# Low halves of queries and keys on VectorE from PSUM, 32 more blocks of P added by GpSimd

**Profiler page.** One profiled execution on the slowest core, in us unless ns is written; L12 is line 12 of the kernel. 1 busy time (PEld: TensorE's weight loads), 2 busy tenths in 40 slices (PEclk: granted clock), 3 DMA queues, 4 the chain that ended last, 5 costly groups with the idle time before them and its releaser, 6 DMA issues.

```text
span 2250.2 us, 39421 instructions
## 1 busy us (share of the span) xinstructions
PE 2147.6 (95%) x13332; PEld 879.0 (39%) x13332; DVE 1668.2 (74%) x4596; ACT 1432.3 (64%) x3014; POOL 1785.5 (79%) x1216
## 2 busy tenths in 40 slices
PE   4899999999999999999999999999999999999996
PEld 2344433433444343343344444343334444434322
DVE  6788788775487878688367877787728787777776
ACT  5566666567666665667755666657676566665564
POOL 3369799798767988979965989978996697997852
PEclk9899999999999999999999999999999999999998
DMA  7213221122232223012132412213114231211101
GB/s 210 70 40 92 54 62 47 42 54 53 67 91 65 71 63 75 27 47 56 41 84 78 100 34 74 64 29 77 30 44 103 58 84 52 73 47 44 34 1 38
DMA packets 236116, 139.34 MB, mean 62 GB/s; under 512 B 159018, under 2 KB 208394, under 8 KB 235914
## 3 DMA queue, kind: packets, MB, share of 16 engines
q1 hardware_dynamic: 235622, 136.76, 24.3%
q10 hardware_dynamic: 292, 0.07, 0.0%
HBM read 39.69 MB, written 16.78 MB: 25 GB/s over the span
## 4 chain that ended last, share of the span: by engine, by line
PE 55%; issue 15%; POOL 11%; DVE 8%; ACT 5%; DMA 4%; SPq 2%; ACTq 0%; POOLq 0%; DVEq 0%
PE acc L1440 9%; PE acc L1424 9%; PE acc L1412 9%; POOL P L935 9%; PE acc L1386 8%; PE acc L1387 7%; PE acc L1388 7%; PE acc L1455 4%; ACT P L1067 3%; DVE acc L1168 2%; DVE MP L1172 2%; PE acc L1428 2%; DMA MROW<-MHL 1%; POOL XP L918 1%; POOL QKL L923 1%
## 5 line engine op out<-in xcount | busy, mean ns | idle before, releaser
L935 POOL TENSOR_TENSOR P<-P 128x1024 f32<-128x1024 f32 (+2 forms) x680 | 1322.8, 1972 | 98.4 <-PE acc L1440 48.9
L1067 ACT ACTIVATE P<-acc 128x512 f32<-128x512 f32 (+2 forms) x1920 | 917.2, 547 | 445.9 <-PE acc L1424 211.9
L1172 DVE TENSOR_REDUCE MP<-acc 128x1 f32<-128x512 f32 (+1 forms) x1088 | 718.4, 678 | 139.8 <-PE acc L1412 136.9
L1412 PE MATMUL acc<-KST,QST 96*128 96x512 f16 (+10 forms) x2112 | 589.9, 333 | 19.8 <-DVE MP L1172 7.4
L1424 PE MATMUL acc<-QST,KST 98*128 98x512 f16 (+2 forms) x1920 | 582.6, 354 | 23.9 <-ACT P L1067 9.1
L1168 DVE CUSTOM_DVE_ANT_0 acc<-acc,CB 128x96 f32<-128x96 f32 (+7 forms) x1024 | 449.9, 454 | 200.2 <-PE acc L1412 197.5
L1440 PE MATMUL acc<-P,V 128*32 128x512 f32 (+2 forms) x3840 | 433.0, 545 | 2.6 <-ACT P L1067 1.6
L1412 PEld LDWEIGHTS acc<-KST,QST 96*128 96x128 f16 x2112 | 190.2, 97 | 369.4 <-DVE MP L1172 68.4
L1424 PEld LDWEIGHTS acc<-QST,KST 98*128 98x128 f16 x1920 | 182.2, 97 | 287.3 <-ACT P L1067 70.5
L923 POOL TENSOR_TENSOR QKL<-SC,QKH 128x384 f16<-128x384 f32 (+1 forms) x128 | 133.2, 1040 | 125.1 <-ACT QKH L1027 124.9
L911 POOL TENSOR_TENSOR RR<-RR,NHALF 128x1 f32<-128x1 f32 (+1 forms) x211 | 122.7, 586 | 89.1 <-DVE RR L1113 61.8
(11 more groups left out here) (143 smaller groups left out, 2414.6 us busy)
## 6 DMA issues: line engine op xcount, KB each, us to landing
QST<-QKH SPq DMA_DIRECT2D x128, 128.0 KB, 3.2
XR<-in_L_attn_x_dram SPq DMA_DIRECT2D x60, 256.0 KB, 2.8
out_dram<-XR SPq DMA_DIRECT2D x60, 256.0 KB, 2.3
KST<-QKH SPq DMA_DIRECT2D x128, 96.0 KB, 2.7
XB<-in_L_attn_x_dram SPq DMA_DIRECT2D x48, 252.0 KB
QST<-QKL SPq DMA_DIRECT2D x64, 128.0 KB, 3.3
KST<-QKL SPq DMA_DIRECT2D x64, 96.0 KB, 2.7
XB<-in_L_attn_x_dram SPq DMA_DIRECT2D x20, 256.0 KB, 3.2
```

The costliest lines, as they stand in the source:

```text
L935: e.tensor_tensor(P[:, acc, h, t0:512], P[:, acc, h, t0:512], P[:, buf, h, t0:512], ALU.add).then_inc(g_s, 1)
L1067: e.activation(P[:, p_buf[u, g, sb_], a, t0:512], bank(*step)[:, t0:512], ACT.Exp, scale=factor).then_inc(a_e, 1)
L1172: e.tensor_reduce(maxima(u, g)[:, r, a, ci:ci + 1], bank(*s)[:, 0:n], AX.X, ALU.max).then_inc(v_m, 1)
L1412: i = e.matmul(bank(*s)[:, 0:n], QST[0:96, h, 128 * r:128 * r + 128], KST[0:96, h, c0:c0 + n], start=True, stop=True)
```

**Timings so far.**

| | before |
|---|---|
| median of 3 runs (range) | 2252.56 us (2250.91 to 2253.05) |
| profiled execution, its time / its span | 2251.94 us / 2250.2 us |
| PE (TensorE matmul) busy | 2147.6 us (95%), x13332 |
| POOL (GpSimd) busy | 1785.5 us (79%), x1216 |
| DVE (VectorE) busy | 1668.2 us (74%), x4596 |
| ACT (ScalarE) busy | 1432.3 us (64%), x3014 |
| chain that ended last | PE 55%; issue 15%; POOL 11%; DVE 8%; ACT 5%; DMA 4% |

**Task.**

```python
h = _layernorm(x)
q, k, v = heads(h @ Wq + bq), heads(h @ Wk + bk), heads(h @ Wv + bv)
att = jnp.einsum('bhtd,bhsd->bhts', q, k) * (1.0 / math.sqrt(D))
att = jnp.where(mask == 0, -jnp.inf, att)      # causal, and cols % 4 != 3
att = jax.nn.softmax(att, axis=-1)
y = jnp.einsum('bhts,bhsd->bhtd', att, v)
x = x + _layernorm(y @ Wp + bp)
idx = jnp.argmax(jax.nn.log_softmax(logits) + gumbel)
x = x + _layernorm(_layernorm(x) @ W[idx] + b[idx])
```

**Patch.** q and k: one ScalarE instruction scales the bank of PSUM in place; the high half is made from the bank (for q in two instructions, which put queries into the order that one of the scaling instructions made before); VectorE makes the low half from the bank (again two instructions for q), and the bank is held until then. The buffer SC[2] is gone. GpSimd has no work on q and k any more. ONPE goes from (0, 4, 6, 7) to (0, 4, 7, 8): block 6 of units j=2 and block 7 of units j=3 go from TensorE's ones-matmuls to GpSimd's additions, 16 + 16 blocks in all. Durations in the scheduler's model follow, and sets become ordered dictionaries there, so every engine's order is made anew.

```diff
     MOST = {"psX": 2, "psW": 2, "psP": 4, "psM": 3, "psS": 4, "psO": 2, "psU": 2, "psH": 2}
-    TURNS = {"open": 1, "SC2": 1, "QKH": 2, "XP0": 1, "XP1": 1, "XTF": 2, "MHL": 1, "MROW": 1,
+    TURNS = {"open": 1, "QKH": 2, "XP0": 1, "XP1": 1, "XTF": 2, "MHL": 1, "MROW": 1,
...
-    ONPE = (0, 4, 6, 7)
+    ONPE = (0, 4, 7, 8)
...
     def emptying(self, job):
 
-        return ("dve", "join", 1 if job[0] == "p" else 3, *job[1:]) if job[0] in "pf" else ("act", "evac", job)
+        if job[0] == "v":
+            return "act", "evac", job
+        return ("dve", "join", 1 if job[0] == "p" else 3, *job[1:]) if job[0] in "pf" else ("dve", "rest", job)
...
-        self.add("act", rank, ns, ("evac", job), [("pe", "proj", job, 3)],
-                 [("SC2", ("gp", "rest", job))] if job[0] in "qk" else [])
+        self.add("act", rank, ns, ("evac", job), [("pe", "proj", job, 3)])
...
-                self.project(job, at, n, 575 if which == "k" else 890,
+                self.project(job, at, n, 555 if which == "k" else 662,
                              turned + used + [("dve", "wlow", 0 if which == "q" else 1, mt)])
-                add("act", at, 420 if which == "k" else 540, ("high", job), [("act", "evac", job)], [("QKH", ("sp", "spread", job))])
-                add("gp", at, 870 if which == "k" else 1110, ("rest", job), [("act", "high", job)])
-                add("sp", at, 1950, ("spread", job), [("gp", "rest", job)])
+                add("act", at, 420 if which == "k" else 620, ("high", job), [("act", "evac", job)], [("QKH", ("sp", "spread", job))])
+                add("dve", at, 475 if which == "k" else 680, ("rest", job), [("act", "high", job)])
+                add("sp", at, 1950, ("spread", job), [("dve", "rest", job)])
...
+        def parts(t, job):
+
+            i = q_slot[job] % 2
+            if job[0] == "k":
+                return [(t[:, i, 0:384].rearrange("p (g f) -> p g f", f=3), slice(0, 384))]
+            v4 = t[:, i, :].rearrange("p (g f) -> p g f", f=4)
+            return [(v4[:, :, 0:3], slice(0, 384)), (v4[:, :, 3:4], slice(384, 512))]
...
-                    sp.wait_ge(g_q, GP["rest", s[1]])
+                    sp.wait_ge(v_q, DV["rest", s[1]])
...
-                elif kind == "rest":
-                    job = s[1]
-                    i, n = q_slot[job] % 2, 384 if job[0] == "k" else 512
-                    gp.wait_ge(a_h, AC["high", job])
-                    e.tensor_tensor(QKL[:, i, 0:n], SC[:, 2, 0:n], QKH[:, i, 0:n], ALU.subtract).then_inc(g_q, 1)
...
                         which, n = int(name == "k"), 384 if name == "k" else 512
-                        at = q_slot[job]
-                        if at:
-                            ac.wait_ge(g_q, GP["rest", q_job[at - 1]])
-                        if which:
-                            e.activation(SC[:, 2, 0:n], ps[:, 0:n], ACT.Identity, bias=BIS[:, 1, i:i + 1],
-                                         scale=CO[:, 1:2]).then_inc(a_q, 1)
-                        else:
-                            v4 = SC[:, 2, :].rearrange("p (g f) -> p g f", f=4)
-                            e.activation(v4[:, :, 0:3], ps[:, 0:384].rearrange("p (g f) -> p g f", f=3), ACT.Identity,
-                                         bias=BIS[:, 0, i:i + 1], scale=CO[:, 0:1]).then_inc(a_q, 1)
-                            e.activation(v4[:, :, 3:4], ps[:, 384:512].rearrange("p (g f) -> p g f", f=1), ACT.Identity,
-                                         bias=BIS[:, 0, i:i + 1], scale=CO[:, 0:1]).then_inc(a_q, 1)
+                        e.activation(ps[:, 0:n], ps[:, 0:n], ACT.Identity, bias=BIS[:, which, i:i + 1],
+                                     scale=CO[:, which:which + 1]).then_inc(a_q, 1)
...
-                    at, n = q_slot[job], 384 if job[0] == "k" else 512
+                    at = q_slot[job]
                     ac.wait_ge(a_q, AC["evac", job])
                     if at > 1:
                         was, wu, wm = q_job[at - 2]
                         ac.wait_ge(d_qk[was][wm], 48 * (wu + 1))
-                    e.activation(QKH[:, at % 2, 0:n], SC[:, 2, 0:n], ACT.Copy).then_inc(a_h, 1)
+                    for o, c in parts(QKH, job):
+                        e.activation(o, bank("proj", job, 0)[:, c].rearrange("p (g f) -> p g f", f=o.shape[2]), ACT.Copy
+                                     ).then_inc(a_h, 1)
...
+                elif kind == "rest":
+                    job = s[1]
+                    dv.wait_ge(a_h, AC["high", job])
+                    for (o, c), (high, _) in zip(parts(QKL, job), parts(QKH, job)):
+                        e.tensor_tensor(o, bank("proj", job, 0)[:, c].rearrange("p (g f) -> p g f", f=o.shape[2]), high,
+                                        ALU.subtract).then_inc(v_q, 1)
```

More of the change, by code:

```diff
@@ L144, in __init__ @@
         for key, (_, _, needs, _) in self.steps.items():
-            for n in set(needs):
+            for n in dict.fromkeys(needs):
                 self.users[n].append(key)
@@ L401, in run @@
     def run(self):
-        left = {key: len(set(step[2])) for key, step in self.steps.items()}
+        left = {key: len(dict.fromkeys(step[2])) for key, step in self.steps.items()}
         lists = {e: [] for e in self.ENGINES}
@@ L518, in backwards @@
                         events.append((now + ns, "free", key))
-                        for n in set(self.steps[key][2]):
+                        for n in dict.fromkeys(self.steps[key][2]):
                             events.append((now + ns + (self.LAG[n[0]] if n[0] != e else 0), "used", n))
@@ L593, in sandwich_block @@
         QKL = sb("QKL", [128, 2, 512], F16)
-        SC = sb("SC", [128, 3, 512], F32)
+        SC = sb("SC", [128, 2, 512], F32)
         RS = sb("RS", [128, 16], F32)
@@ L647, in sandwich_block @@
             sem(n) for n in ("a_p", "a_w", "a_n", "a_c", "a_h", "a_e", "a_o", "a_s", "a_q", "a_v", "a_z"))
-        v_p, v_c, v_w, v_f, v_ln, v_n, v_m, v_s, v_o, v_t, v_j, v_z, v_k, v_b = (
-            sem(n) for n in ("v_p", "v_c", "v_w", "v_f", "v_ln", "v_n", "v_m", "v_s", "v_o", "v_t", "v_j", "v_z", "v_k", "v_b"))
-        g_k, g_ln, g_p, g_q, g_s, g_o = (sem(n) for n in ("g_k", "g_ln", "g_p", "g_q", "g_s", "g_o"))
+        v_p, v_c, v_w, v_f, v_ln, v_n, v_m, v_s, v_o, v_t, v_j, v_z, v_k, v_b, v_q = (
+            sem(n) for n in ("v_p", "v_c", "v_w", "v_f", "v_ln", "v_n", "v_m", "v_s", "v_o", "v_t", "v_j", "v_z", "v_k", "v_b", "v_q"))
+        g_k, g_ln, g_p, g_s, g_o = (sem(n) for n in ("g_k", "g_ln", "g_p", "g_s", "g_o"))
         d_k, d_cf, d_cb, d_lg, d_lu, d_b, d_bp, d_bf = (
@@ L682, in sandwich_block @@
             "score": ("qk", 1), "pv": ("pv", 1), "sum": ("u", 1)}[s[0]])
-        AC = counted(order.act, lambda s: ({"q": ("q", 2), "k": ("q", 1), "v": ("v", 1)}[s[1][0]] if s[0] == "evac" else
+        AC = counted(order.act, lambda s: ({"q": ("q", 1), "k": ("q", 1), "v": ("v", 1)}[s[1][0]] if s[0] == "evac" else
                                            {"load_b": (None, 0), "choose": ("p", 4), "whigh": ("w", 1), "exp": ("e", 1),
-                                            "ohigh": ("o", 1), "square": ("s", 1), "high": ("h", 1), "cast": ("c", 1), "norm": ("n", 2), "centre": ("z", 4)}[s[0]]))
+                                            "ohigh": ("o", 1), "square": ("s", 1), "high": ("h", 2 if s[0] == "high" and s[1][0] == "q" else 1), "cast": ("c", 1), "norm": ("n", 2), "centre": ("z", 4)}[s[0]]))
         DV = counted(order.dve, lambda s: {
@@ L688, in sandwich_block @@
             "allmax": ("p", 2), "scales": ("p", (16, 12, 6)[s[-1]] if s[0] == "scales" else 0), "wlow": ("w", 1),
-            "fold": ("f", 5 if s[0] == "fold" and len(s) > 2 else 1), "join": ("j", 1), "centre": ("z", 2), "stats": ("ln", 1 if s[0] == "stats" and s[1] % 2 else 4), "bias": ("b", 1), "norm": ("n", 1),
+            "fold": ("f", 5 if s[0] == "fold" and len(s) > 2 else 1), "join": ("j", 1), "centre": ("z", 2), "stats": ("ln", 1 if s[0] == "stats" and s[1] % 2 else 4), "bias": ("b", 1), "rest": ("q", 2 if s[0] == "rest" and s[1][0] == "q" else 1), "norm": ("n", 1),
             "peak": ("m", 1), "peaks": ("m", 3), "mask": ("k", 1), "add": ("s", 1), "invert": ("o", 3), "out": ("t", 1)}[s[0]])
         GP = counted(order.gp, lambda s: {
-            "kconst": ("k", 1), "rstd": ("ln", 1), "low": ("p", 1), "rest": ("q", 1), "add": ("s", 1),
+            "kconst": ("k", 1), "rstd": ("ln", 1), "low": ("p", 1), "add": ("s", 1),
             "olow": ("o", 1)}[s[0]])
@@ L715, in emptied @@
             if engine == "dve":
-                return {"peak": v_m, "peaks": v_m, "fold": v_f, "allmax": v_p, "scales": v_p, "out": v_t, "join": v_j}[step[0]], DV[step]
+                return {"peak": v_m, "peaks": v_m, "fold": v_f, "allmax": v_p, "scales": v_p, "out": v_t, "join": v_j, "rest": v_q}[step[0]], DV[step]
             if step[0] == "evac":
```

**Forecast.** The prediction took TensorE to bound the kernel: 34 us saved there, less 10 us for GpSimd and 3 us for VectorE, gave 21 us, so 2231 us, with a range of 2213 to 2250 us.

**Outcome.** New time over old: 0.9975, so close to no change.

The changed kernel takes 2247.41 us (median of 15 runs) beside 2253.05 us for the kernel before in the same rounds: a ratio of 0.9975, 95% interval 0.9967 to 0.9983. That is 5.6 us faster, where 22 us were forecast. 2247 us is inside the stated range, but the gain is a quarter of the one predicted.

A forecast was written before the change was run, and what follows sets the result against it.

The forecast's parts named there:

- TensorE bounds the kernel, so what it loses comes off the time: Whole kernel: TensorE, busy 2147.6 of 2250.2 us, was the limit, so most of its removed work should come off.
- The 34 us for the 32 sets of ones-matmuls: On TensorE: 32 of 128 sets removed at 1.06 us each, 34 us, the term on the path.
- GpSimd's extra additions, 10 us taken back: Late in units j=2 or 3: 64 additions of 2.37 us, 152 us, delay last sums and P's release; about 10 us lost.
- VectorE's subtractions, some 85 us of work and 3 us of loss: On VectorE: 128 subtractions from PSUM, off the path on average, but delaying peak reductions and holding banks; 3 us lost.
- The way it named to a slower kernel: Ends of long units: GpSimd becomes the limit, 43 us against 34 saved, about 2262 us; chance of slower 0.12.
- ScalarE about nothing: On ScalarE: q's two scaling instructions, 669 and 578 ns, become one; strided cost moves to the high half; about nothing.

**Why the prediction was wrong.**

**The main cause.** A gain of 22 us was forecast and 5.6 us came. The time of TensorE was taken for the path because TensorE read as 95% busy, and it was on the path only by turns with GpSimd. With the 32 sets of ones-matmuls left out of the kernel before and no work added anywhere, the kernel lost 4.7 us (2.5 to 7.0), not 27 to 34; with 61 of GpSimd's additions cut short too it lost 22.1 us, while those additions alone were worth 6.1 us. The change does the opposite of the second cut: it takes 27 us from TensorE and gives the same blocks to GpSimd as 61 additions of 2.37 us (three more, in the last unit, go to VectorE).

**"TensorE bounds the kernel, so what it loses comes off the time".** This is the step that failed. Busy time told it wrongly in two ways. A record of TensorE is longer than the time it holds the engine (a set of ones-matmuls 1.06 us by its busy time, 0.86 us by the step in the chain), so short stalls vanish in the overlap: with 27 us of work gone the busy share went only from 95.4% to 94.8%. The Trainium skill, page "Perfetto Trace Analysis", section "Identifying the Most-Contended Engine", calls matmul busy time a poor measure of how close TensorE is to its limit, because pipelined instructions look smaller in the trace, and occupancy a fair one for GpSimd. This case agrees with the rule, as 95% busy was worth 4.7 us of 27, and GpSimd was busy 59.65 of 60 us in a stretch of the kernel before where TensorE read 57.86; the reason differs here, as the records of a set make up more time than it holds the engine (1.06 against 0.86 us). And the chain of the kernel before already had 11% in GpSimd and 15% in issue, part of which is the inside of its additions; the prediction did not use that line.

**The 34 us for the 32 sets of ones-matmuls** was mis-sized too: 0.86 us a set in the chain makes it 27.5 us.

**GpSimd's extra additions, 10 us taken back.** The count was 61 on GpSimd, some 145 us, not 64 and 152 us. The size held within a wide interval: cut to 8 columns in the changed kernel's own order, they gave about 10 us (3 to 17). What was missed is that GpSimd's load of before held back the saving as well, which is a different term.

**VectorE's subtractions, some 85 us of work and 3 us of loss.** They measured 99 us (70.9 + 28.1), of which VectorE's busy time as a whole shows 70 to 75 us, and the loss did not show. With the low halves moved and the 32 blocks left on TensorE the kernel was 8.3 us faster than before (5.4 to 11.3), in an order of its own: relieving GpSimd of 133 us looks worth more than VectorE and the held banks cost, though a part of the 8.3 us can be the new order. The prediction gave that relief no value of its own. The way it named to a slower kernel, GpSimd as the limit at the ends of the long units, is the mechanism that took the gain. With the blocks moved and the low halves left on GpSimd the kernel was 20 us slower, GpSimd 1929.4 us busy. Up to 16 us of that, an estimate from the mean granted clocks of 0.983 and 0.990, is TensorE running at the lower of its two clock levels after it had paused; the prediction had no term for this. In the changed kernel the mean was 0.989, by the same estimate some 2 us.

**ScalarE about nothing.** Right: 1432.3 us before, 1427.4 after. For q there is one scaling of 754 ns in place of two of 669 and 578, and two instructions for the high half, of 499 and 462 ns, in place of one of 630.

**Put together,** the low halves alone gave 8.3 us, and adding the 32 blocks to that gave 2.7 us back (0.9975 against 0.9963, intervals overlapping). These sizes carry a doubt: one redrawn order each of the same work moved the kernel before by -4.3 us and the changed one by +5.4 us, which left it level with the kernel before. So the 5.6 us is a property of these two orders; that the two changes are better than none by any fixed amount isn't shown. The 20 us of the blocks alone are well above that spread. The 22 us of both cuts and their excess over the single cuts, 11.3 us, were measured in one order, so the doubt doesn't touch them.

**Left open:** with the moved additions short, the changed kernel was 15.8 us faster than the kernel before, still short of the 27 us; in the kernel before with its additions short, the same 27 us were worth 16.0 us. GpSimd holds a part of the rest: pieces of issue as long as one of its additions, nearly all next to one, make up 132.0 us of the chain with both cuts, and 74.5 us with the additions alone short. How large a part isn't shown. In the changed kernel TensorE's weight loads waited 76.3 + 51.4 us for VectorE's peak reductions, before 68.4 + 52.4 us, so VectorE may hold some; no run isolates it.

**What to carry to other kernels.**

When two engines are near full in the same stretch, work moved from one to the other is worth little until the receiver has been relieved: price a saving by cutting it alone, cutting the other engine alone, and cutting both, in the same instruction order. Read the chain's share by engine beside the busy shares; an engine at 79% that is full for whole stretches can be the second bound. And where a scheduler draws the orders, redraw them with a trivial change before a difference of a quarter per cent is believed. Read the mean granted clock too: in the slowest kernel here it was 0.983 in place of 0.990, which is worth up to 16 us by the estimate above.

**What the runs showed of the hardware that was not expected.**

- GpSimd's fp32 addition takes 2.37 us for 1024 elements a partition and 0.23 us for 16. The Trainium skill, page "GPSIMD Engine Reference", section "Elementwise — side-by-side cycle accounting", has 4497 ns for an addition of 2048; the trace agrees, with 53% of that for half the elements.
- An instruction that writes every fourth element of 128 is hardly cheaper than one of 384: ScalarE's high half takes 462 and 499 ns, and VectorE's subtraction from PSUM 440 and 554 ns (the group of 384 holds q's part, three of every four elements, and k's whole). How much of this is length and how much the stride isn't shown. Splitting q into two costs most of a second instruction.
- A set of four fp32 matmuls of 512 columns takes 1.00 us in the chain behind a matmul of another kind and 0.86 us behind another such set.
- TensorE's granted clock fell after short pauses in the middle of the kernel: with the 32 blocks moved and the low halves left on GpSimd, TensorE was busy 0.83 of the 2 us from 340 us on, and the granted clock of the next 4 us was 0.50. Over the span the mean was 0.983, in the kernel before 0.990.
